# Three constant matmuls in three places of TensorE's routing program, the Relu of softplus moved from VectorE to ScalarE, and another interleaving of two sequence pairs

**Profiler page.** The page is one execution under the profiler, slowest core; times in us unless marked ns, Lnnn a source line. Parts: engine busy times, 40 slices in busy tenths (PEclk is TensorE's granted clock), DMA queues, the critical chain, the costliest instruction groups (busy, mean ns, idle before and its releaser), DMA issues.

```text
span 535.3 us, 7363 instructions; the slowest of 8 cores (532.2 to 535.3 us)
## 1 busy us (share of the span) xinstructions
PE 418.9 (78%) x2456; PEld 273.4 (51%) x2456; DVE 380.9 (71%) x896; ACT 289.0 (54%) x576; POOL 157.2 (29%) x91
## 2 busy tenths in 40 slices
PE   3588888779768888899997565767687768999983
PEld 1233565556545556599874212222232356888872
DVE  6788744436754653246577789998999987888884
ACT  6213464554555455645336575554455135989883
POOL 5003000103310001001012048999689400133235
PEclk9997999888999999999999775897978989999998
DMA  5061720011002200000002354676492000000001
GB/s 134 6 160 39 189 87 1 2 23 38 2 1 59 80 1 2 1 1 1 1 1 41 122 121 146 150 174 140 118 187 69 2 0 0 2 1 1 1 1 39
DMA packets 14404, 28.70 MB, mean 54 GB/s; under 512 B 1224, under 2 KB 8672, under 8 KB 14240
## 3 DMA queue, kind: packets, MB, share of 16 engines
q1 hardware_dynamic: 14368, 28.25, 21.5%
HBM read 24.31 MB, written 0.66 MB: 47 GB/s over the span
## 4 chain that ended last, share of the span: by engine, by line
PE 41%; DVE 21%; ACT 15%; issue 13%; POOL 6%; DMA 3%; POOLq 0%; SPq 0%; DVEq 0%; ACTq 0%
DVE sb_mx L1041 4%; POOL sb_stack L1777 3%; PE ps_am L720 3%; PE ps_wide L702 3%; DVE ps_wide L1224 3%; ACT sb_tmp L1522 2%; PE ps_bb L805 2%; PE ps_am L805 2%; ACT sb_stack L1644 2%; PE ps_wide L628 2%; PE ps_wide L848 2%; ACT sb_stack L1660 2%; PE ps_wide L869 2%; PE ps_wide L704 2%; DMA sb_rows<-in_x 2%
## 5 line engine op out<-in xcount | busy, mean ns | idle before, releaser
L848 PE MATMUL ps_wide<-sb_stack,sb_first 128*128 128x512 f32 x128 | 74.5, 725 | 32.7 <-DVE sb_stack L1234 22.7
L1777 POOL TENSOR_TENSOR sb_stack<-sb_stack 128x1024 f32<-128x1024 f32 x32 | 74.6, 2353 | 24.4 <-DVE sb_stack L1242 20.3
L848 PEld LDWEIGHTS ps_wide<-sb_stack,sb_first 128*128 128x128 f32 x128 | 26.9, 226 | 77.2 <-DVE sb_stack L1234 39.1
L1522 ACT ACTIVATE sb_tmp<-ps_wide 128x384 f32<-128x384 f32 x92 | 42.7, 489 | 42.8 <-PE ps_wide L706 28.4
L702 PE MATMUL ps_wide<-sb_masks 128*128 128x256 bf16 x128 | 36.6, 286 | 11.9 <-ACT sb_tmp L1522 9.0
L1737 POOL TENSOR_TENSOR sb_turned<-sb_turned,sb_stack 128x512 f32<-128x512 f32 x16 | 22.7, 1418 | 73.8 <-ACT sb_stack L1660 73.8
L1616 ACT ACTIVATE ps_bb<-sb_tmp,sb_rest 128x255 f32<-128x255 f32 x64 | 27.7, 465 | 28.3 <-DVE ps_wide L1224 17.3
L1766 POOL TENSOR_TENSOR sb_rstd<-sb_ve,sb_minus_half 128x4 f32<-128x4 f32 (+1 forms) x10 | 13.0, 1298 | 100.0 <-DVE sb_ve L1340 91.0
L1041 DVE TENSOR_REDUCE sb_mx<-ps_wide 128x2 f32<-128x512 f32 (+1 forms) x48 | 30.8, 682 | 13.5 <-PE ps_wide L679 13.3
L1224 DVE TENSOR_TENSOR_SCAN ps_wide<-ps_am,sb_stack 128x512 f32<-128x512 f32 x32 | 38.0, 1212 | 2.7 <-ACT ps_bb L1616 2.5
L1616 ACT ACTIVATE ps_am<-sb_tmp,sb_rest 128x255 f32<-128x255 f32 x64 | 27.4, 464 | 21.4 <-DVE ps_wide L1224 20.6
(11 more groups left out here) (240 smaller groups left out, 1166.8 us busy)
## 6 DMA issues: line engine op xcount, KB each, us to landing
sb_stack<-bc_scratch SPq DMA_DIRECT2D x16, 512.0 KB, 7.4
sb_res<-bc_scratch SPq DMA_DIRECT2D x8, 512.0 KB, 6.0
sb_tmp<-bc_scratch SPq DMA_DIRECT2D x8, 512.0 KB, 6.0
sb_k_masked<-sb_tmp SPq DMA_DIRECT2D x32, 96.0 KB
sb_gu_raw<-in_gate_up SPq DMA_DIRECT2D x2, 1024.0 KB, 9.6
sb_w_raw<-in_w SPq DMA_DIRECT2D x1, 1024.0 KB, 7.7
sb_attn<-in_attn SPq DMA_DIRECT2D x1, 704.5 KB, 7.8
sb_rest<-in_rest SPq DMA_DIRECT2D x1, 524.5 KB, 5.7
```

The costliest lines, as they stand in the source:

```text
L848: mm(my.wide.buf(("y", chunks[c][0])), ident[:, :], my.hsr.buf(use), start=False, stop=(use[1:] == (NCH - 1, 1)), skip_group_check=True).t ...
L1522: A(my.pr.buf(use), my.wide.buf(use)[:, 0:PROB], ACT.Exp, scale=SCALE).then_inc(my.wide.sem_free(use), 1)
L1777: G(my.dbr.buf(use).rearrange("p (j d t) -> p j d t", j=2, d=ND), my.brow[:, c % ROW_BUFS, :, :].unsqueeze(2).to_broadcast([P, 2, ND, S]), ...
```

**Old kernel.**

- median of 3 runs: 538.59 us (536.52 to 539.09)
- profiled execution: 537.35 us, span of its slowest core 535.3 us
- spans of the 8 cores: 532.2 to 535.3 us
- mean granted TensorE clock of the cores: 0.915 to 0.932
- TensorE matmul: busy 418.9 us (78%), 2456 instructions
- TensorE weight load: busy 273.4 us (51%)
- VectorE: busy 380.9 us (71%), 896 instructions
- ScalarE: busy 289.0 us (54%), 576 instructions
- GpSimd: busy 157.2 us (29%), 91 instructions

**Computes.**

```python
x = x + attn16(layernorm(x))                        # layer 0: rope, 16 heads of 8, causal
z = layernorm(x)
x = x + (z + attn(layernorm(z) * w1)                # a block with its own attention ...
           + moe(layernorm(...) * w2))              # ... and 8 experts (F = 256), 2 per token, gelu
# layer 1: a selective state-space block
n = layernorm(layernorm(x))
u, z = n @ W_in                                     # 256 channels each
u = silu(conv4(u) + conv_b)
dt_in, B, C = u @ W_x                               # 8, 16, 16
dt = softplus(dt_in @ W_dt + dt_bias)
h = exp(dt * A) * h + dt * B * u                    # 16 states per channel, over 256 steps
y = (sum_n h * C + u * D) * silu(z)
x = x + y @ W_out
# second expert layer: 16 experts (F = 128), 4 per token
logits = n2 @ router_weight + router_bias           # n2 = layernorm(x)
gate, up = n2 @ gate_up_proj + gate_up_bias
down = ((clip(up) + 1) * gate * sigmoid(1.702 * gate)) @ down_proj + down_bias
x = x + sum over the 4 experts of top_k(softmax(logits)) of weight * down
```

**Modification.** Three things are changed, and nothing else.

1. TensorE gets a function `fill`, which multiplies two constants (the bf16 identity and the causal mask repeated four times, 512 columns) into PSUM bank am, whose content nobody reads at that point. Each pair calls it with 3 matmuls in three places: behind the turn of the normed rows, behind the router's logits (ahead of expert 0), and behind expert 0 (ahead of the turn of the gates). That is 18 matmuls per core.
2. max(x + dt_bias, 0) of softplus, two 128x512 instructions per pair, goes from VectorE to ScalarE as Relu, each behind the Abs of the same bank. The bank is then released by ScalarE.
3. All five MERGE strings are new: on TensorE 158 of 323 slots stand at another place (by 9 places at most), on VectorE 138 (5), on ScalarE 194 (9), on GpSimd 230 (9), on SyncE 272 (11). Each pair's own order of slots stays. On TensorE pair 0's expert slots 5 and 6 now come behind pair 1's 9 and 10; the other moves lie ahead of the experts.

```diff
 MERGE = {
     "tensor": (
-        "0100010011000001100000101010110101000101001011010010010001001000101010100111011011011011011010101101"
-        "1110010001010100110101110011010100110101001110110001111001100001110110010001001100101110011001010110"
-        "0011111101101100100110010111101100010111001110010100011011100111111001101000000001101001000001011111"
-        "11100111100000000101101"
+        "0000111001000100100000101010110100010101001011000101010010001000101010100111011011011011011010101100"
+        "1111010001010110010101101110010110011001111101010011010001100010101111001100101111010111000110100110"
+        "0111011010001011110110111000110000100101001000100111010111011110110111000010000010101001000001011111"
+        "11111001100000000101101"
...
@@ tensor @@
+            def fill(my, times):
+
+                for _ in range(times):
+                    mm(my.am.bufs[0], identb, mask_qk.unsqueeze(1).to_broadcast([P, NT, P]), start=True, stop=True)
+
...
+            def norm_m1_slot(my):
+                nb_turn(my, "yhT", NORM_M1)
+                fill(my, 3)
+
             def route1_slot(my):
                 pe.wait_ge(low_split, len(SPLITS))
                 route(my, "router1", 2, router1, E1)
+                fill(my, 3)
                 gate_up(my, 0)
+                fill(my, 3)
...
@@ vector @@
-            def softplus_x(my):
-
-                for d in range(ND):
-                    dve.wait_ge(*my.wide.filled(("dt", d)))
-                    dve.wait_ge(*my.spa_ready.at(d + 1))
-                    V.tensor_scalar(my.sp_x[:, d * T:(d + 1) * T], my.wide.buf(("dt", d)),
-                                    dt_bias[:, d:d + 1], 0.0, ALU.add, ALU.max).then_inc(my.wide.sem_free(("dt", d)), 1)
...
-                    "conv": convolve, "dt": softplus_x, "softplus": softplus_w, "dt_u": dt_u_slot, ...
+                    "conv": convolve, "softplus": softplus_w, "dt_u": dt_u_slot, ...
@@ scalar, softplus_exp @@
                     act.wait_ge(*my.wide.filled(("dt", d)))
                     A(my.sp_e[:, d * T:(d + 1) * T], my.wide.buf(("dt", d)), ACT.Abs, bias=dt_bias[:, d:d + 1])\
                         .then_inc(my.spa_ready.sem, 1)
+                    A(my.sp_x[:, d * T:(d + 1) * T], my.wide.buf(("dt", d)), ACT.Relu, bias=dt_bias[:, d:d + 1])\
+                        .then_inc(my.wide.sem_free(("dt", d)), 1)
```

More of the change, by code:

```diff
@@ L197 @@
     "sync": (
[L198 to L201, removed]
+        "0000110110001000010000001001001100011100101011000001000100011101101100111110010010111111110000101010"
+        "0101001100011100010110111001000100111011011010111100011000001010011011111110111101000000001000010011"
@@ L202 @@
+        "1111100100111101011110110111011110100110100000000111101001101101110101111001100110110101111111101011"
+        "00000001000001000000101"
     ),
     "tensor": (
-        "0100010011000001100000101010110101000101001011010010010001001000101010100111011011011011011010101101"
-        "1110010001010100110101110011010100110101001110110001111001100001110110010001001100101110011001010110"
-        "0011111101101100100110010111101100010111001110010100011011100111111001101000000001101001000001011111"
@@ L207 @@
-        "11100111100000000101101"
+        "0000111001000100100000101010110100010101001011000101010010001000101010100111011011011011011010101100"
+        "1111010001010110010101101110010110011001111101010011010001100010101111001100101111010111000110100110"
+        "0111011010001011110110111000110000100101001000100111010111011110110111000010000010101001000001011111"
+        "11111001100000000101101"
     ),
     "vector": (
-        "0010010101000001010000010111011001010001010110010000100000011010101001101111001110110011101011101000"
@@ L211 @@
-        "1111001011000110011011010010101001110111001000011010110000101101101111010100101011110101010010011011"
-        "0101010101011101001010101111001101010101110101010010101110101010010111000100010010101001100000011111"
-        "11100111100000000110110"
+        "0001011001000001010000001101101100100101010101001001000010001001101010101001111101111100110010110101"
+        "0110101010011010101001010100111010010111011000011100011000101011101111010101001010111010101010011101"
+        "0101010101101101101010111101010001010110110101000101011110101010010110001100010010101001100000011111"
@@ L214 @@
+        "11111001100000000110101"
     ),
     "scalar": (
[L216 to L219, removed]
+        "0000011000110001000100101101100010000011100111000110100001001001011000010111010101011111100101100110"
@@ L220 @@
+        "1111100001011001010101011111000111001001101100100101001000101010111111001100111111000001000101011110"
+        "0110011101111111010101010111001100100001110000111011001101110101000000010111101100001010000001011111"
+        "11111001100000000101011"
     ),
     "gpsimd": (
-        "0000000010010000110011001010010011001001001101001010000001011000011110011010011101110111101101110110"
-        "1111001111110001101010101100011000110110010000000111000111101001101010101010110010011000111101011010"
@@ L224 @@
-        "1010111010011010001001110111111010101101101110100101010100001001000001110101100101110001000001011111"
-        "11010111110000000001101"
+        "0000000010000011010011100001010100110001010010001110010010001010110100101001110111011101110010111111"
+        "1100000001111111000110111010011101110000000010111010011001011110010111001100101101100000101101001011"
+        "1001110011101100111101000011100111101110101101001011010010000000010101011101100101000011000010111111"
+        "10111110100000001011001"
@@ L953, in _ @@
                     "softplus": softplus_slot, "times": times_slot, "y": project_out,
-                    "norm_m1": lambda my: nb_turn(my, "yhT", NORM_M1), "route1": route1_slot, "bias": bias_slot,
+                    "norm_m1": norm_m1_slot, "route1": route1_slot, "bias": bias_slot,
                     "expert1": expert1_slot}
@@ L1460, in _ @@
                     "stats_b": stats_b_slot, "norm_b": lambda my: normed(my, STAT_B, my.x2, my.nb, my.xl),
-                    "conv": convolve, "dt": softplus_x, "softplus": softplus_w, "dt_u": dt_u_slot, "chunk": lambda my, c: scan(my, c, 0), "times": times_slot,
+                    "conv": convolve, "softplus": softplus_w, "dt_u": dt_u_slot, "chunk": lambda my, c: scan(my, c, 0), "times": times_slot,
                     "scan": lambda my, c: scan(my, c, 1),
```

**After the run.** New time over old: 0.995, so faster.

| | before | changed |
|---|---|---|
| median | 538.52 us (7 runs, 536.52 to 539.46) | 536.04 us (7 runs, 534.96 to 536.45) |
| ratio to before, 95% interval | | 0.995 (0.9936 to 0.9964) |
| profiled execution | 537.35 us, span 535.3 us | 535.81 us, span 533.9 us |
| spans of the 8 cores | 532.2 to 535.3 us | 527.8 to 533.9 us |

A forecast was written before the change was run, and what follows sets the result against it. The prediction took TensorE's chain in the routing, with its fallen clock, and a full VectorE in the scan as the bounds. Its terms, 0.9 + 1.4 = 2.3 us off 538.6, gave a forecast of 536.2 us, range 531.5 to 540.5.

The forecast's parts named there:

- net 0.9 us: Routing on TensorE: constant matmuls keep the clock full and give back 1.6 us, less 0.7 us paid ahead of the turn.
- a fixed price of 1.6 us: Routing: fallen TensorE clock costs five steps 0.20 us each, the turn about 0.4 and the first step behind it 0.2.
- 1.4 us on pair 0, nothing on pair 1: Scan: two maxima of pair 0, 0.7 us each, leave VectorE; pair 1's lie where other waits end last.
- leave VectorE while it is full: Scan: VectorE is busy 10.00 of 10.00 us when pair 0's two maxima go, giving about 1.4 us.
- zero with a wide margin: The new orders on all engines: counted as zero gain, with a wide margin.
- An order can hardly shorten their work: VectorE and GpSimd, at 9.00 and 9.67 of 10, are nearly full already, so the orders count zero.
- The two scan windows that the prediction quoted: Scan: VectorE 10.00 of 10.00 us with ScalarE 3.8 us free; VectorE and GpSimd at 9.00 and 9.67 of 10.
- The rival that the prediction named: Scan: VectorE waits for GpSimd's inputs or late decays, 2.35 us for two or three chunks, giving 542 us; slower 0.19.

**Why the total was right and its terms were not.**

The prediction was 2.3 us off 538.6, which is 536.3 and was given as 536.2: 0.9 us from the constant matmuls, 1.4 us from moving the maxima to ScalarE as Relu, and nothing from the new orders. The kernel became 2.5 us faster (538.52 to 536.04 us). One term was right for the kernel before, one had the wrong place and the wrong reason, one was wrongly zero, and a loss of 3 us was missing.

The main cause of the measured gain is a wait of 2.6 us that the new orders took out of the scan: its second half fell from 54.8 to 52.4 us (medians of the 8 cores, cut at the same instructions). The routing fell by another 0.9 us by the constant matmuls, which also kept TensorE's clock from falling there. Up to the middle of the scan the changed kernel is 1.8 us ahead (366.7 to 364.9 us), but 1.2 us of that lie ahead of the changed softplus, and executions of kernels that are the same up to there differ by 1 us, so little of it is shown. The gain needed its parts together: with the constant matmuls left out of the changed kernel it took 1.0028 of the time before, with the old orders put back 1.0042. Against the 5 us that stages became shorter stand 3.4 us that were lost in the last 15, where VectorE ran into GpSimd.

1. **The constants, "net 0.9 us".** Right for the kernel before: with them alone the routing (pair 0's expert 0 to expert 2) fell from 11.72 to 10.83 us, on every core, and the kernel took 0.9962 of its time. As a term of this change it was too small. Taking them out of the changed kernel costs 0.8% (from 0.995 to 1.0028 of the time before), about 4 us, where the prediction had 0.9. Then the routing takes 11.4 to 11.6 us on some cores and 14.1 to 15.5 us on others, with the granted clock at 0.50 there, 1.2 GHz, up to the first experts, and the slowest core decides. The kernel before ran at the good end on all 8 cores, which the prediction took for a fixed price of 1.6 us; with other work ahead of the routing it was lost on some cores. Three kernels without constants, each with a gain ahead of the routing, had this slow routing on some cores and came out slower or not faster: Relu alone at 1.0101 (its last stage was 2.6 us longer as well), a better order of 8 sums in the scan at 1.0026, which is not told from 1, and the changed kernel less the constants at 1.0028. What decides on which core the clock falls isn't shown by the runs. By the Trainium skill, page "TensorE: Matmul & The Clock Gate", section "Part 1: The HAM clock gate", the clock has two levels and is chosen from TensorE's recent activity; the two levels agree with what was measured (steps of 0.43 and 0.23 us for the same matmul).

2. **Relu, "1.4 us on pair 0, nothing on pair 1".** The 1.4 us were to come from maxima that leave VectorE while it is full, but neither pair's lie there. Pair 1's come at 312 us, at the start of the scan, where VectorE still has holes. The window just ahead of them in the kernel before (busy time and count of PE, PEld, DVE, ACT and POOL, then clock, DMA share and GB/s):

```profile
305.00:310.00 5.00, 3.43 (x4) 0.59 (x4) 2.44 (x3) 4.97 (x9) 2.52 (x2) 0.66 0.00 0
```

Taking them off VectorE gave nothing. With the maxima moved and nothing else changed it took 21.63 us from the first step of pair 1's convolution to pair 1's own dt*u, and 21.64 before. The gain was at pair 0's maxima, which come first, at 289 us, ahead of the scan, where VectorE isn't full either (3.06 of 5 us from 285 on). From the first Abs of pair 0's softplus on ScalarE to the first step of pair 1's convolution on VectorE it took 10.86 us before and 8.4 us with the maxima moved. So the name of the pair was right and the reason wrong: the step that failed is "leave VectorE while it is full", and what counted was the PSUM bank that these maxima held. It is now released by ScalarE. On one core TensorE's next use of a bank started at 291.7 us without a wait, instead of 292.5 us behind a 0.67 us wait for VectorE's maximum, and pair 1's projections and convolution follow from there. On another core, where the stretch fell from 10.87 to 8.86 us, those projections began 1.0 us earlier behind the Abs. Their 8 matmuls then took 4.41 us instead of 5.47, at a granted clock of 0.66 instead of 0.50, so about half of the gain there is the clock's. In the changed kernel, with its other orders, the stretch takes 10.03 us, so only 0.8 us of the 2.4 are left of it. And as a change by itself Relu didn't pay: the kernel took 1.0101 of the time before, by the low clock in the routing and by the tail of point 4.

3. **The orders, "zero with a wide margin".** This failed most. "An order can hardly shorten their work" is true of busy time and missed the holes: VectorE waited 2.6 us in the middle of the scan for a finished sum, since TensorE's fixed order had held three of pair 1's sums back behind one of pair 0 whose input VectorE made later. TensorE waited 2.3 us for that input and then ran 7 sums, 14 matmuls, in one row of 9.3 us, most of it at a granted clock of 0.50 (365 to 370 us on the slowest core, 0.50 to 0.77 over the cores). At the full clock's 0.86 us from sum to sum it would be an estimated 6.2 us. The two scan windows that the prediction quoted were both full; the hole lay between them. Changing the place of 8 sums in TensorE's program alone removed VectorE's wait and that long row, left the clock at 1.00 there on all 8 cores and took 2.7 us off the second half of the scan; how much of that is the order's and how much the clock's isn't parted. The changed kernel has that gain (54.8 to 52.4 us). The orders alone were slower (1.0109): written for a VectorE without the maxima, they made it wait 6.0 us for them, and the routing took 14.1 to 15.5 us on four cores. In the other direction, Relu and the constants in the old orders stood at 1.0042, so with both in place the new orders are worth about 0.9%, some 5 us (its interval is 1% wide). There the second half of the scan goes from 54.2 to 52.4 us, and on six of the 8 cores the way from the last scan to pair 0's expert 0 goes from 17.6 to 15.6 us, the routing from 12.2 to 10.8 and the four experts behind it from 11.1 to 9.7 us: there the granted clock was low from the scan on (0.71 from 400 to 410 us on one of them) and no longer is.

4. **What was missing on the other side.** The last stage grew from 14.9 to 18.3 us. The rival that the prediction named, VectorE waiting for GpSimd in the scan, wasn't it: the longest such wait in the middle of the scan was 0.7 us. Moving the maxima made VectorE's program 8 instructions shorter (1132 to 1124 with their waits), and in all four kernels with 1124, on all 8 cores, instruction 1083 (counted from 0) starts 0.42 us after the end of the semaphore instruction ahead of it, where the same instruction otherwise starts after 0.055 us. From there two multiplications of the last experts start 0.07 and 0.4 us behind a GpSimd addition instead of ahead of it and take 1.74 and 1.63 us instead of 0.69: 0.37 + 1.05 + 0.94 us, 2.4 us together. TensorE waits 3.5 us for the second of them, its granted clock falls from 1.00 to 0.50, and its next 8 matmuls take 2.08 us instead of 1.16, which is most of the rest. In the five kernels with 1132 instructions neither the late instruction nor the pair of stretched multiplications was there, and putting idle instructions in for the moved ones brought the tail back to 15.1 us and the kernel to 534.0 us, 0.9906 of before. (A lone last multiplication behind a GpSimd addition, at 1.8 us, is in some cores of those five kernels too.) So without this loss the change would have been worth about 5 us (534.0 against 539.05 us), not 2.5.

That the stretch is a meeting of the two engines is shown by who starts first: where VectorE starts 0.3 us ahead, its multiplication takes 0.69 us and GpSimd's addition 1.53 instead of 1.27; where it starts behind, it ends 0.55 us after the addition. The Trainium skill, page "SBUF — State Buffer", section "Who interferes with whom", says that a VectorE instruction with two SBUF inputs and a GpSimd instruction that reads SBUF exclude each other, and that issue order decides who blocks; this case agrees in both directions.

Why instruction 1083 starts late is not proved, but the traces hold a trail. In all nine kernels, on all 8 cores, one packet of 8192 bytes of an instruction queue starts just behind instruction 1083 of VectorE: 0.1 to 0.5 us after its start in the kernels with 1132 instructions, 0.6 to 0.9 us in those with 1124. In the first, 1083 is an instruction in a row that runs without a gap; in the second it is the first one behind a semaphore wait, and what shows there is the 0.42 us. So the place in the program seems to be fixed, and the 8 instructions only changed what stands at it. The Trainium skill, page "Runtime: NRT & Kernel Launch", section "Instruction fetch mechanics", describes instructions fetched in blocks ahead of the engine, mostly hidden. A border of such a block at 1083 would fit. The page's blocks are of 16 KiB, the packets here of 8 KiB, and the packets don't say for which engine they are.

So the forecast of 536.2 us was met by luck, because terms that were left out cancelled: about 2.4 us from the orders in the scan and more from the constants than the 0.9 us counted, against 3.4 us lost in the tail and 1.4 us counted for maxima that gave none, with 0.8 us at most from the others.

**What to carry to other kernels.**

Look for holes in the chain stage by stage before calling an order worthless; two full windows say nothing of the one between them. Where a kernel's end depends on TensorE's clock behind a thin stretch, judge every other change with the clock held, or a real gain can vanish from the measured time. And when instructions move from one engine to another, compare the far end of the trace too: here the two engines' phase changed by 0.4 us there, and the last stage grew by 3.4.

**What the runs showed of the hardware that was not expected.**

- The same program on cores of the same chip took 11.4 or 15.5 us for the same stretch, with a granted clock of 0.98 to 1.00 on a quick core and 0.50 to 0.57 on a slow one.
- Eight instructions less in an engine's program, about 200 us earlier, shifted one instruction near its end by 0.37 us on all cores, in four kernels of four; idle instructions in their place undid it. In all nine kernels a packet of 8192 bytes of an instruction queue starts just behind that place of the program.
- A 128x512 multiplication of VectorE that starts 0.07 us behind a GpSimd addition takes 1.74 us instead of 0.69; one that starts 0.3 us ahead of it costs nothing to VectorE and 0.26 us to GpSimd.
